# Two node ranges of 48 columns in place of one of 96 in the edge sums of a graph layer

## What was changed

The four tiles of a group become two pairs. Each pair has its own first node, and its one-hots have 48 columns. In `hm` the first pair's one-hots lie left of each tile's messages and the second pair's lie right of them. A pair's matmul thus covers one-hots and messages in 145 columns; tile 1 comes first and covers 290, so that every column that is added to later has been started. The result has the first pair's nodes in columns 0 to 47, the Gram matrix in 48 to 144, and the second pair's nodes in 145 to 192. VectorE adds the two node parts to `agg` one after the other, the second after the first one's semaphore, and reads two node numbers in place of one. The data stay within 48 nodes for each pair, which the kernel tests as it tested 96 before. The core of the diff:

```diff
-WIN = 96
+WIN = 48
...
-HW = WIN + C + 1
+HT = WIN + M1
+HB = 3 * HT
+HW = HT + M1 + WIN
...
-        hm = sb("hm", [P, BODY, TPG, HW])
+        hm = sb("hm", [P, BODY, 2 * HB])
...
+        def msg_of(j, n=TPG):
+            return hm[:, j, WIN:WIN + TPG * HT].rearrange("p (t w) -> p t w", w=HT)[:, 0:n, 0:M1]
+        def pair_hots(j):
+            return hm[:, j, :].rearrange("p (h w) -> p h w", w=HB)[:, :, 0:2 * HT].rearrange(
+                "p h (t w) -> p h t w", w=HT)[:, :, :, 0:WIN]
...
-                    wait(pe, win_added, g - 1)
+                    wait(pe, win_added, 2 * g - 2)
                     pe.wait_ge(hot_built, g + 1)
-                    for t in range(n):
-                        last = nc.tensor.matmul(pd[0:M1, j % 2, 0:HW], hm[:, j, t, WIN:HW], hm[:, j, t, :],
-                                                start=(t == 0), stop=(t == n - 1))
+                    for t in (1, 0, 2, 3)[0:n]:
+                        at_tile, at_out, width = t * HT, WIN * (t // 2), HW if t == 1 else HT
+                        last = nc.tensor.matmul(pd[0:M1, j % 2, at_out:at_out + width],
+                                                hm[:, j, at_tile + WIN:at_tile + WIN + M1],
+                                                hm[:, j, at_tile + at_out:at_tile + at_out + width],
+                                                start=(t == 1), stop=(t == (3 if n == TPG else 0)))
...
-            V.memset(hm[:, :, :, HW - 1:HW], 1.0)
+            for j in range(BODY):
+                V.memset(msg_of(j)[:, :, C:M1], 1.0)
+                V.memset(hm[:, j, 2 * HT:2 * HT + WIN], 0.0)
...
-                    V.tensor_tensor(hm[:, j, 0:n, 0:WIN],
+                    V.tensor_tensor(pair_hots(j)[:, 0:n, :, :],
...
-                    V.tensor_tensor(gram[:, :], gram[:, :], pd[0:M1, j % 2, WIN:HW], ALU.add).then_inc(gram_added, 1)
+                    V.tensor_tensor(gram[:, :], gram[:, :], pd[0:M1, j % 2, WIN:HT], ALU.add).then_inc(gram_added, 1)
...
-                    wait(dve, win_added, g)
-                    V.tensor_tensor(agg[:, bass.ds(base, WIN)], agg[:, bass.ds(base, WIN)], pd[0:M1, j % 2, 0:WIN],
-                                    ALU.add).then_inc(win_added, 1)
+                    for h in range(n // 2):
+                        part = agg[:, bass.ds(at_node[h], WIN)]
+                        wait(dve, win_added, 2 * g + h)
+                        V.tensor_tensor(part, part, pd[0:M1, j % 2, h * HT:h * HT + WIN], ALU.add).then_inc(
+                            win_added, 1)
...
-                        base = dve.value_load(bases[0:1, bass.ds(num(i, j), 1)], min_val=0, max_val=N - 1)
+                        _, at_node = nc.values_load_multi_w_load_instructions(
+                            bases[0:1, 2 * num(i, j):2 * num(i, j) + 2], [mybir.EngineType.DVE], min_val=0,
+                            max_val=N - 1, ...
```

More of the change, by code:

```diff
@@ L28 @@
 EP = NG * GROUP
-WIN = 96
+WIN = 48
+PAIR = 2 * TILE
+NPAIR = 2 * NG
 NB = -(-(N + WIN) // P)
@@ L44 @@
 REL_N = 2 * ROW_F // GROUP
+PAIR_N = ROW_F // PAIR
 BODY = 4
@@ L65 @@
 HOT_AT = VEC_AT + 7
-NODES_AT = HOT_AT + TWIN + WIN
+NODES_AT = HOT_AT + TWIN
 PACKED = NODES_AT + -(-N // P)
@@ L143, in graph_layer @@
         src_idx = sb("src_idx", [P, NTILES], i32)
-        bases = sb("bases", [1, NG + NTILES], i32)
-        row_base = sb("row_base", [ROWS, 10], i32)
-        row_first = sb("row_first", [ROWS, 10])
+        bases = sb("bases", [1, NPAIR + NTILES], i32)
+        row_base = sb("row_base", [ROWS, 8 + PAIR_N], i32)
+        row_first = sb("row_first", [ROWS, 8 + PAIR_N])
         r_sb = sb("r_sb", [P, 2, 2 * GROUP])
         rel_sq = r_sb[0:ROWS, :, :]
-        hm = sb("hm", [P, BODY, TPG, HW])
-        rel_out = hm[:, :, :, :].rearrange("p j t w -> p (j t w)").bitcast(bf16)[0:ROWS, 0:6 * ROW_F].rearrange(
+        hm = sb("hm", [P, BODY, 2 * HB])
+        rel_out = hm[:, :, :].rearrange("p j w -> p (j w)").bitcast(bf16)[0:ROWS, 0:6 * ROW_F].rearrange(
             "p (k f) -> p k f", k=6)
@@ L156, in graph_layer @@
         dst_c = dst_at[:, 0:NTILES].bitcast(i32)
-        base_c = sb("base_c", [P, NG], i32)
+        base_c = sb("base_c", [P, NPAIR], i32)
         zeros = sb("zeros", [P, NP // 10])
@@ L179, in graph_layer @@
         we_stack = sb("we_stack", [P, P], bf16)
-        hot_coef = sb("hot_coef", [P, WIN], bf16)
         sc = sb("sc", [C, 16])
@@ L475, in nodes, with gen_hots @@
             return min(512, N - 512 * q)
+        def msg_of(j, n=TPG):
[3 more added lines that the diff above has]
+                "p h (t w) -> p h t w", w=HT)[:, :, :, 0:WIN]
+        def gen_hots():
+            return hm[:, 0, 0:TPG * HT].rearrange("p (t w) -> p t w", w=HT)[:, :, 0:WIN]
         def part_at(k):
@@ L589, in _ @@
                         _, at_node = nc.values_load_multi_w_load_instructions(
-                            bases[0:1, NG + g * TPG:NG + (g + 2) * TPG], [mybir.EngineType.SP], min_val=0,
+                            bases[0:1, NPAIR + g * TPG:NPAIR + (g + 2) * TPG], [mybir.EngineType.SP], min_val=0,
                             max_val=N - 1,
@@ L692, in _ @@
             act.dma_start(bases[:, :], tile_bases).then_inc(dst_in, 16)
-            act.dma_start(base_c[:, :], tile_bases[:, 0:NG].to_broadcast([P, NG])).then_inc(cols_in, 16)
+            act.dma_start(base_c[:, :], tile_bases[:, 0:NPAIR].to_broadcast([P, NPAIR])).then_inc(cols_in, 16)
             def keep_h(q):
@@ L808, in keep_messages @@
                     act.wait_ge(pre_added, g + 1)
-                    nc.scalar.activation(hm[:, j, 0:n, WIN:WIN + C],
+                    nc.scalar.activation(msg_of(j, n)[:, :, 0:C],
                                          pc[:, j % 2, 0:n * C].rearrange("p (t c) -> p t c", c=C),
@@ L848, in _ @@
                     act.wait_ge(gen_pre, g + 1)
-                    nc.scalar.activation(hm[:, 0, :, WIN:WIN + C],
+                    nc.scalar.activation(msg_of(0)[:, :, 0:C],
                                          pc[:, 0, 0:TPG * C].rearrange("p (t c) -> p t c", c=C),
@@ L1034, in _ @@
                     for t in range(TPG):
-                        last = nc.tensor.matmul(pd[0:M1, 1, 0:M1], hm[:, 0, t, WIN:HW], hm[:, 0, t, WIN:HW],
+                        last = nc.tensor.matmul(pd[0:M1, 1, 0:M1], msg_of(0)[:, t, :], msg_of(0)[:, t, :],
                                                 start=(t == 0), stop=(t == TPG - 1))
@@ L1040, in _ @@
                         for t in range(TPG):
-                            last = nc.tensor.matmul(pd[0:M1, 0, 0:WIN], hm[:, 0, t, WIN:HW], hm[:, 0, t, 0:WIN],
+                            last = nc.tensor.matmul(pd[0:M1, 0, 0:WIN], msg_of(0)[:, t, :], gen_hots()[:, t, :],
                                                     start=(t == 0), stop=(t == TPG - 1))
@@ L1075, in _ @@
             V.memset(xs[:, :, :], 0.0)
-            V.memset(hot_coef[:, :], 0.0)
             V.memset(gram[:, :], 0.0)
@@ L1136, in _ @@
             V.tensor_copy(we_stack[0:KX, M1:M1 + TWIN], pk[0:KX, HOT_AT:HOT_AT + TWIN])
-            V.tensor_copy(hot_coef[0:KX, :], pk[0:KX, HOT_AT + TWIN:HOT_AT + TWIN + WIN])
             dve.wait_ge(dst_in, 48)
             link(V.tensor_copy(row_first[:, :], row_base[:, :]))
-            for k, (at_base, n_base) in enumerate(((0, 8), (8, 2))):
+            for k, (at_base, n_base) in enumerate(((0, 8), (8, PAIR_N))):
                 n = ROW_F // n_base
@@ L1215, in _ @@
             dve.wait_ge(rel_stored, 16 * 6)
-            V.memset(hm[:, :, :, HW - 1:HW], 1.0)
+            for j in range(BODY):
+                V.memset(msg_of(j)[:, :, C:M1], 1.0)
+                V.memset(hm[:, j, 2 * HT:2 * HT + WIN], 0.0)
             dve.wait_ge(p_kept, NQ + RAW)
             dve.wait_ge(cols_in, 32)
-            V.tensor_tensor(dst_at[:, 0:NTILES].rearrange("p (g t) -> p g t", t=TPG),
-                            dst_c[:, :].rearrange("p (g t) -> p g t", t=TPG),
-                            base_c[:, :].unsqueeze(2).to_broadcast([P, NG, TPG]), ALU.subtract).then_inc(ramp_kept, 1)
+            V.tensor_tensor(dst_at[:, 0:NTILES].rearrange("p (h t) -> p h t", t=2),
+                            dst_c[:, :].rearrange("p (h t) -> p h t", t=2),
+                            base_c[:, :].unsqueeze(2).to_broadcast([P, NPAIR, 2]), ALU.subtract).then_inc(ramp_kept, 1)
             dve.wait_ge(shift_made, 1)
@@ L1254, in build_hot @@
                         return
-                    g, n = num(i, j), tiles(i, j)
+                    g, n = num(i, j), tiles(i, j) // 2
                     wait(dve, win_summed, g - 3)
-                    V.tensor_tensor(hm[:, j, 0:n, 0:WIN],
-                                    dst_at[:, g * TPG:g * TPG + n].unsqueeze(2).to_broadcast([P, n, WIN]),
-                                    window_ramp.unsqueeze(1).to_broadcast([P, n, WIN]),
+                    V.tensor_tensor(pair_hots(j)[:, 0:n, :, :],
```

(33 more changed lines are left out.)

## The computation

```python
h = relu(layernorm(x))
node = mlp(h, W_node)                 # mlp: relu(v @ W + b), then normalised over all rows, times g, plus beta
edge = mlp(edge_attr, W_edge)
msg  = mlp(concat([h[src], h[dst], edge], axis=1), W_msg)
out  = x + segment_sum(msg, dst, 6250) + node
```

## Baseline

| what | before |
|---|---|
| time, median of 3 | 988.1 us |
| span of the profiled execution | 989.9 us |
| TensorE busy | 773.9 us (78%) |
| VectorE busy | 662.5 us (67%) |
| GpSimd busy | 717.1 us (72%) |
| ScalarE busy | 380.2 us (38%) |
| window-sum matmuls, line 989 | 1,564 records, 292.8 us |
| one-hots of the window, line 1258 | 196 times, mean 550 ns |
| addition to `gram`, line 1285 | 196 times, mean 256 ns |
| addition to `agg`, line 1290 | 196 times, mean 248 ns |
| TensorE clock granted, 700 to 800 us | 1.00 |

### Its profile

How to read it: one execution, slowest core, us unless ns; L and a number is a source line. 1 busy time by engine, 2 the same in 40 slices (tenths; PEclk the granted TensorE clock), 3 DMA queues, 4 the chain that set the end, 5 groups by cost and what they waited for, 6 DMA issues and landing times.

```text
span 989.9 us, 21860 instructions
## 1 busy us (share of the span) xinstructions
PE 773.9 (78%) x4750; PEld 622.5 (63%) x4822; DVE 662.5 (67%) x1590; ACT 380.2 (38%) x648; POOL 717.1 (72%) x762
## 2 busy tenths in 40 slices
PE   1744695666438888888878888989999899899998
PEld 1714472222138777777777777777777778777784
DVE  7667868788835555555577775666767766766665
ACT  2743597666413333333344443222222222222230
POOL 6777777777777777777777777777777777777730
PEclk9856798556559999999999999999999999999999
DMA  9476523333543333333444433333333323332313
GB/s 294 119 269 179 132 72 75 81 80 80 131 104 74 72 73 73 76 73 72 91 102 92 100 72 83 66 64 77 64 66 75 67 64 76 64 66 64 67 42 98
DMA packets 102661, 91.31 MB, mean 92 GB/s; under 512 B 73637, under 2 KB 78389, under 8 KB 102408
## 3 DMA queue, kind: packets, MB, share of 16 engines
q1 hardware_dynamic: 76144, 51.04, 19.6%
q0 software_dynamic: 24256, 37.31, 17.6%
q10 hardware_dynamic: 2136, 1.62, 0.6%
HBM read 72.00 MB, written 14.54 MB: 87 GB/s over the span
## 4 chain that ended last, share of the span: by engine, by line
SPq 29%; PE 29%; issue 13%; DVE 11%; ACTq 7%; ACT 5%; DMA 4%; DVEq 1%
SPq L596 15%; PE pd L989 9%; PE pb L1001 7%; ACTq L823 5%; PE pc L978 4%; DVE ring L1332 4%; SPq L538 4%; SPq L589 4%; PE pc L876 3%; SPq L524 2%; ACTq L413 2%; SPq L580 2%; DMA big_a<-zeros 2%; PE pa L918 1%; DMA xs<-x_stack 1%
## 5 line engine op out<-in xcount | busy, mean ns | idle before, releaser
L642 POOL DMA_INDIRECT ring<-p_table,src_idx x710 | 671.2, 945 | 216.5 <-issue 194.9
L989 PE MATMUL pd<-hm 128*97 128x193 f32 x1564 | 292.8, 329 | 0.0
L978 PEld LDWEIGHTS pc<-w3q,r_sb 128*128 128x128 f32 x1564 | 201.4, 194 | 101.8 <-issue 50.2
L978 PE MATMUL pc<-w3q,r_sb 128*128 128x96 f32 x1564 | 210.1, 278 | 64.5 <-issue 30.7
L989 PEld LDWEIGHTS pd<-hm 128*97 128x97 f32 x1564 | 246.0, 166 | 3.4
L799 ACT ACTIVATE r_sb<-pa 128x512 f32<-128x512 f32 x196 | 116.7, 596 | 274.2 <-issue 173.3
L1285 DVE TENSOR_TENSOR gram<-gram,pd 97x97 f32<-97x97 f32 x196 | 50.2, 256 | 174.6 <-PE pd L989 166.6
L809 ACT ACTIVATE hm<-pc 128x384 f32<-128x384 f32 x196 | 96.1, 490 | 181.6 <-DVE pc L1279 173.2
L1182 DVE BATCH_NORM_STATS2 edge_st<-r_sb 96x512 f32 (+1 forms) x196 | 121.5, 675 | 35.6 <-ACT r_sb L761 34.2
L1279 DVE TENSOR_TENSOR pc<-pc,ring 128x384 f32<-128x384 f32 x194 | 108.4, 559 | 43.2 <-PE pc L978 42.8
L1001 PE MATMUL pb<-ring 128*128 128x288 bf16 x784 | 112.4, 287 | 21.7 <-DVE ring L1332 21.7
(11 more groups left out here) (125 smaller groups left out, 477.9 us busy)
## 6 DMA issues: line engine op xcount, KB each, us to landing
w3q<-q_table SPq DMA_DIRECT2D x782, 11.2 KB
ring<-p_table,src_idx POOLq DMA_INDIRECT x710
ln_buf<-p_table ACTq DMA_DIRECT2D x704, 0.4 KB
xs<-x_stack SPq DMA_DIRECT2D x98, 72.0 KB
x_stack<-ring SPq DMA_DIRECT2D x6, 980.0 KB, 5.6
xs<-x_stack SPq DMA_DIRECT2D x98, 60.0 KB
ln_buf<-p_table SPq DMA_DIRECT2D x320, 0.4 KB
ring<-in_x_nodes SPq DMA_DIRECT2D x5, 480.0 KB, 10.8
```

Source lines behind the costliest of these rows:

```text
L642: nc.gpsimd.indirect_dma_start(out=ring[:, tile * C:(tile + 1) * C], out_offset=None, in_=table, in_offset=bass.IndirectOffsetOnAxis(ap=id ...
L978: last = nc.tensor.matmul(pc[:, j % 2, t * C:(t + 1) * C], r_sb[:, j % 2, t * TILE:(t + 1) * TILE], w3q[:, j, t, :], start=True, stop=True)
L989: last = nc.tensor.matmul(pd[0:M1, j % 2, 0:HW], hm[:, j, t, WIN:HW], hm[:, j, t, :], start=(t == 0), stop=(t == n - 1))
```

## Forecast, written ahead of the run

SyncE's issue of q rows was to pace the loop up to about 560 us, then TensorE. Ring groups +5.8 us, other groups -3.4 and memsets +0.6 summed to +3 us: 991.2 us, range 985.5 to 996.

## Timing with the edit

The kernel now needs 1.5% more time.

The changed kernel takes 1003.43 us (median of 4, 1000.53 to 1006.21) beside 988.21 us for the kernel before (987.52 to 990.27): the ratio is 1.0154, 95% interval 1.0136 to 1.0172. It is slower by 15.2 us, outside the predicted range and on the predicted side. The profiled execution of the change, the slowest of the four, took 1006.21 us, with a span of 1004.4 us.

What follows compares the result with a forecast made beforehand.

Steps and rivals of the forecast that it cites:

- the predicted side: Whole kernel: slower, with a chance of 0.55, against 0.25 for the same and 0.20 for faster.
- The ring: Near-gather groups, 600 to 960 us: window sum, additions to gram and agg, one-hots, near matmuls; 0.12 us lost per turn.
- 0.18 us more for the two halves: Agg's addition before the one-hots: halves of 0.20 us plus semaphore, then 0.11, make 0.34 in place of 0.16 us.
- The number of groups: Near-gather stretch: about 48 ring groups lose 0.12 us each, +5.8 us.
- The window sum: TensorE's matmuls over 725 columns in place of 772: 0.08 us less, taken as 0.06 since weight loads may bind.
- some 57 other groups: Groups that TensorE paces outside the 48 ring groups: each gains 0.06 us, -3.4 us.
- The first half of the loop, paced by the issue of transfers: Main loop up to about 560 us: SyncE issues the q rows, so TensorE's or VectorE's changes are mostly hidden.
- Seven more memsets, 0.6 us: Ahead of the loop: seven additional memsets add about 0.6 us.
- The other side, about 980.5 us if the wait hides: Loads do not bind, second addition's wait hides: all 105 TensorE-paced groups gain 0.08 us; chance of faster 0.20.

## Looking back

### Why the prediction was right in its direction and wrong in its size

The main cause of the measured slowdown is that VectorE's second addition to agg waits for the end of the first, in front of the one-hots that TensorE waits for. Two additions with that wait put 0.54 us between the first one's start and the one-hots, one addition 0.16. The kernel before with nothing but its addition cut in two took 1011.11 us in place of 989.04. The changed kernel with the two joined to one took 984.9 us beside the same 989.04, and with both kept but the second not waiting for the first, 989.0 beside 987.22 for the kernel before.

- *The ring.* The prediction named the ring of window sum, addition to gram, addition to agg, one-hots and near matmuls as what the change acts on, and said that it would close more slowly. That was right: the 80 groups that have the near gather (those one-hots and matmuls, which fetch the rows of four late groups) took 350.3 us in place of 333.0, and a turn of the ring, from one addition to gram to the next, grew from 4.85 to 5.15 us.
- *The step that failed: 0.18 us more for the two halves.* It is 0.38. The prediction took 0.20 us for the first half, which leaves 0.03 for the semaphore, and let the one-hots follow the second half after 0.11; for the last two it had no row, and even behind the one addition of before the one-hots came after 0.16. The first half did take 0.20 to 0.21 us, but the second started 0.33 us after it, 0.12 us behind its end, and the one-hots came 0.21 us after that. The Trainium skill, in Perfetto Trace Analysis, section "DVE / Act Engine Instruction (TENSOR_ADD, Activation, etc)", has a Vector instruction's reported end at the acknowledged write, and the semaphore's update visible only after that; the trace agrees, with 0.12 us from the first half's end to the second's start.
- *The number of groups.* The prediction let 48 groups lose, about as many as the waits of TensorE for the one-hots that it had counted (51). The typical steps from group to group show four of every five groups in the near stretch slower, some 64 of 80: 4.85 became 5.15 (twice), 3.86 became 4.15, and the first of every five, which took 4.85 to 5.35 before (4.97 in the mean), took 5.15. Only the fifth, without near matmuls, gained: 2.39 to 2.31. So 48 x 0.30 + 16 x 0.18 - 16 x 0.08 = 16.0 us; the rest of the 17.3 measured is a few steps that were up to 0.38 us longer than their like, for a reason that was not looked for. The prediction had 48 x 0.12 = 5.8.
- *The window sum.* Predicted 0.06 us shorter, with a remark that weight loads might bind at this width. It is 0.08 us shorter (1.33 to 1.25 us), as the count of columns (725 in place of 772) has it, so the loads did not bind. Of the predicted gain of 3.4 us in some 57 other groups, 1.3 us shows in the 16 near groups without near matmuls and 0.6 us from group 186 to 195. The first of every five, also outside the 48, lost, and in groups 0 to 106 scatter hides what there was to gain.
- *The first half of the loop, paced by the issue of transfers, was to hide gains and losses.* Nothing that shows speaks against it: groups 0 to 106 took 1.7 us more, 323.9 in place of 322.2, and the traces of the five variants that were run have 317.6 to 323.1 there, so a gain or a loss of this size cannot be told.
- *Seven more memsets, 0.6 us.* The eight memsets start at 274.52 us and the next instruction at 274.75; the one of before was followed after 0.04 us. So it is about 0.2 us, too little to matter. (The prediction's terms add up to 991.1 us, and those of its other side to 980.3, where it gives 991.2 and 980.5; nothing hangs on that.)
- *The other side, about 980.5 us if the wait hides.* It does not hide. With one addition, and so no wait, the kernel came to 984.9 us: the loop then met another limit, and VectorE waited 7.5 us in all for rows that GpSimd had not yet gathered.

The second register read, which the prediction left out, does not count: with one read in place of two the changed kernel took 1002.11 us beside 1003.43.

### What to carry to other kernels

Half the columns do not make the pieces of a small instruction half as long: 96 columns took 248 ns, and 48 took 202. Before such a cut, look for what starts right behind the instruction. Here the next instruction started 0.16 us after the one addition, while that still ran; where that is so, a wait for a piece's end, put in by the cut, delays what follows by the whole duration and the signal besides (0.21 and 0.12 us here). And if an engine looks idle in a ring, ask who closes the ring: VectorE was busy for 65% of the span, and a quarter of a microsecond of it, in the wrong place, cost more than the shorter matmuls gave.

### What the runs showed of the hardware that was not expected

- Waiting for the end of the preceding VectorE instruction cost 0.27 us here, more than the second addition itself (0.11 us): without the wait the second addition started 0.11 us after the first, which lasts 0.20, and with it 0.33 us after. The Trainium skill, in VectorE: DVE Perf Modes, section "The DRAIN you can't avoid", found that eight copies took as long with a semaphore after each as with one after the last. The two additions differ from that: with the wait they held up the one-hots for 0.54 us, without it for 0.27, and here the measurement decides.
- Work put into the gap neither shortened nor lengthened it: with gram's addition between the two halves the second still started 0.33 us after the first. What is gained is only that gram's own 0.17 us are no longer in front of them, and 0.10 of that was lost again, because the addition to agg, whose address comes from a register, started 0.12 us behind the window sum where gram's started 0.02. Why it starts later was not tried.
